# The second attention of an eight-stage network: keys projected once, a ones column beside V, outputs two steps later, and unsplit queries and masked keys in the scores

## The chip, the cores and the metric

The kernel runs on one core of one Trainium2 chip. The metric is device time in microseconds (us) for one launch, from the chip, as the median of three runs. Beside it stands one execution taken by the hardware profiler; its trace gives all rows below.

## The reference, cut to what matters

The network adds eight stages to its input `x` (8 x 128 tokens of 512 features), each on a layer-normed copy of `x`. The change is in the third stage, the second attention. Each of the eight batches has 128 queries and 128 keys of its own, with 32 query heads of 16 features that share 8 key and value heads:

```python
def _L1_xattn_ref(query, key, value, Wq, Wk, Wv, Wo):
    rep = NUM_HEADS // NUM_KV_HEADS                    # 32 // 8
    q = (query @ Wq).reshape(b, sq, NUM_HEADS, HEAD_DIM).transpose(0, 2, 1, 3)
    k = (key @ Wk).reshape(b, sk, NUM_KV_HEADS, HEAD_DIM).transpose(0, 2, 1, 3)
    v = (value @ Wv).reshape(b, sk, NUM_KV_HEADS, HEAD_DIM).transpose(0, 2, 1, 3)
    k = jnp.repeat(k, rep, axis=1)
    v = jnp.repeat(v, rep, axis=1)
    scores = jnp.einsum('bhqd,bhkd->bhqk', q, k) * HEAD_DIM ** (-0.5)
    probs = jax.nn.softmax(scores, axis=-1)
    out = jnp.einsum('bhqk,bhkd->bqhd', probs, v)
    return out.reshape(b, sq, DIM) @ Wo
...
x = x + _L1_xattn_ref(_layernorm(x, axis=-1), ctx_4096, ctx_4096, L1_xattn_Wq, L1_xattn_Wk, L1_xattn_Wv, L1_xattn_Wo)
```

The other stages are the same in both kernels.

## The kernel before, in words

The whole network is written as straight programs for the five engines, one block per stage, with semaphores between the engines. Each engine works through its own list in order. Most matrix products keep fp32 accuracy by splitting both operands into a high part (fp32r) and the rest: `mm3` (lines 54 to 59) issues three matmuls, high by high, high by low, low by high. A product of plain fp32 tiles is one call, which the trace shows as two matmul instructions, each with its weight load; a transpose is one.

`attn1_stage` (lines 811 to 1179) begins with a norm stage, which leaves the normed tokens transposed in `M.nT`, as a pair. The transposed context is there already, in `M.cT`. During the norm the sync engine issues the first loads (`prefetch`, line 843). Then comes a prologue: V is projected for all tokens (line 999), copied, turned and copied to `v`; the keys of the first turn are projected in two pieces of 512 tokens (lines 1002 and 1009), the queries in one (line 1003).

The stage goes through four turns ("chunks") of eight heads. A turn has its own 128 columns of the query and key weights, which the sync engine loads ahead (lines 918 to 924) and ACT and GpSimd split (`hi_w`, `lo_w`), and its own 128 rows of the output weights (`hi_o`, line 1108). In each turn there are eight steps, one for each batch of 128 tokens, so 32 steps in all. One block of the loop `run` (line 883) holds eight steps; three go through it as a hardware loop, the last is written out without what a further turn would need.

A head has 16 features, so four heads share 64 partitions. Keys are copied four times, each copy with the features of three heads set to zero by `head_mask` (`kM`, line 1042 for the high part on ACT, line 1129 for the low part on DVE). A score is then one product of 64 partitions, with the queries of four heads as weights and 4 x 128 masked keys as moving columns; two of these, `j` = 0 and 1, for the lower and the upper 64 partitions, give the scores of eight heads in PSUM banks 0 and 1 (line 950, through `mm3`).

In a step PE's list is (line 983): the scores of the next block; the turn of the normalised output of the block before (line 974); the eight transposes of the probabilities (line 958); half of a projection of a coming piece, where one is due (`piece_of`, line 895: of the keys or of the queries, lines 937 and 938); the output projection of the block before (line 981); the eight products of probabilities with V (line 968), whose V columns are picked by the turn's number. The scores wait for the exponentials of the block before, since they go into the same banks: `j` = 0 for the first four, `j` = 1 for all eight.

ACT (line 1057) splits the turned output (line 1055), takes the exponentials of the next block (line 1050, with the sum of each row through the accumulator), and copies the low half of the transposed probabilities (line 1065) between the two groups of four; after that the query and key copies. DVE (line 1148) takes the row maxima of the next block (line 1134), the low part of the turned output (line 1139), the copy of the high half of the transposes (line 1157), the addition to `x` (line 1144, with the next norm's statistics in the last turn, line 145), the reciprocal of the row sums (line 1162), the low parts of the keys, and the normalised output (line 1166).

Of the kernel before, what the change touches and what calls it, by code (L numbers as in the profile page):

```python
# [810 lines left out]
def attn1_stage(nc, M, A):  # L811
# [5 lines left out]

# [9 lines left out]
    with ExitStack() as ctx:  # L827
        S = Scope(nc, M, ctx, "a1")
        raw_v = S.sb("raw_v", [P, KC, P])
        raw_qk = S.sb("raw_qk", [P, KC, 2, P])  # L830
        raw_o = S.sb("raw_o", [P, D])
# [4 lines left out]
        def load_qk(sp, c):  # L836
            sp.dma_start(raw_qk[:], A["L1_xattn_Wqk"][bass.ds(c, 1)].rearrange("g p c w n -> (g p) c w n")
                         ).then_inc(s.qk_loaded, 16)

        def load_o(sp, c):  # L840
            sp.dma_start(raw_o[:], A["L1_xattn_Wo"][bass.ds(c, 1)].rearrange("g p n -> (g p) n")).then_inc(s.o_loaded, 16)
# [9 lines left out]
        w_qk = S.pair("w_qk", [P, KC, 2, P])  # L851
# [8 lines left out]
        sums = S.sb("sums", [P, 2, HEADS])  # L860
# [5 lines left out]
        s.vT_copied, s.v_turned = S.sems("vT_copied v_turned")  # L866
        s.v_copied, s.q_hi, s.k_hi, s.scored = S.sems("v_copied q_hi k_hi scored")
        s.max_ready, s.p_turned, s.o_made = S.sems("max_ready p_turned o_made")
        s.inverted, s.o_normed, s.o_turned, s.oT_hi = S.sems("inverted o_normed o_turned oT_hi")
        s.wk_split, s.wq_split, s.o_split, s.exped = S.sems("wk_split wq_split o_split exped", primed=True)  # L870
        s.pT_low_copied, s.pT_high_copied = S.sems("pT_low_copied pT_high_copied", primed=True)
        s.oT_split, s.q_made, s.k_made = S.sems("oT_split q_made k_made", primed=True)
        s.q_split, s.k_split, s.y_made, s.y_added = S.sems("q_split k_split y_made y_added", primed=True)
        [s.k_copied] = S.sems("k_copied", primed=True)
# [4 lines left out]
        O_TURNED = O[:, 2 * P:3 * P]  # L879
# [15 lines left out]
        def piece_of(c, b):  # L895

            t, k = b % NB, b // NB
            if t in (1, 2):
                return 0, 2 * k + 1, t - 1
            if t == 0:  # L900
                return 1, 2 * k + 1, 1
            if c is LAST:
                return None
            return {3: (1, 2 * k + 2, 0), 4: (1, 2 * k + 2, 1), 5: (0, 2 * k + 2, 0), 6: (0, 2 * k + 2, 1),
                    7: (1, 2 * k + 3, 0)}[t]

        def k_masks_of(c, b):

            t, k = b % NB, b // NB
            if t in (0, 1):  # L910
                return 2 * k + 1, ((0, 1), (2, 3))[t]
            if t in (4, 5) and c is not LAST:
                return 2 * k + 2, ((0, 1), (2, 3))[t - 4]
            return None, ()

        @block.sync
        def _(sp):
            with sp.Fori(1, CHUNKS) as c:

                sp.wait_ge(s.wk_split, primed(c, 1, 0))  # L920
                sp.wait_ge(s.wq_split, primed(c, 1, 0))
                load_qk(sp, c)
                sp.wait_ge(s.o_split, primed(c, 1, 0))
                load_o(sp, c)

        @block.tensor
        def _(pe):
            def project(c, w, piece, halves):

                made, read, weights = ((s.q_made, s.q_split, s.wq_split), (s.k_made, s.k_copied, s.wk_split))[w]  # L930
                tokens = slice(piece % 2 * HALF, (piece % 2 + 1) * HALF)
                if 0 in halves:
                    pe.wait_ge(weights, primed(c, 1, piece // 2 + 1))
                    pe.wait_ge(read, primed(c, 2, piece))
                for half in halves:
                    for k in (2 * half, 2 * half + 1):
                        last = mm3(pe, (Q_BANK, K_BANK)[w], part(w_qk, slice(None), k, w),
                                   part((M.nT, M.cT)[w], slice(None), k, tokens), k == 0, k == KC - 1)
                if 1 in halves:
                    last.then_inc(made, 1)  # L940

            def score(c, b):
                if b % 4 == 0:
                    piece = b // 4
                    pe.wait_ge(s.q_split, primed(c, 2, piece + 1))
                    pe.wait_ge(s.k_split, primed(c, 2 * QUAD, QUAD * (piece + 1)))
# [14 lines left out]
            def weigh_v(c, b):  # L961
                pe.wait_ge(s.oT_split, primed(c, NB, b))
                for h in range(HEADS):
                    if h % QUAD == 0:
                        pe.wait_ge(pT_copied[h // QUAD], primed(c, NB, b + 1))

                    first = (c + b // NB) * (2 * HD) + (h // QUAD) * HD
                    last = pe.matmul(O[:, h * HD:(h + 1) * HD], pT[:, h], v[:, b % NB, bass.ds(first, HD)],
                                     start=True, stop=True)
# [1981 lines left out]
```

## Time and profile before

| What | us |
|---|---|
| Median of 3 runs (2536.99 to 2541.54) | 2539.04 |
| The profiled execution's own time | 2541.11 |
| Its span, first to last instruction | 2539.3 |
| PE busy, share of the span | 2204.4 (87%) |
| DVE busy | 1572.0 (62%) |
| ACT busy | 1174.5 (46%) |
| GpSimd busy | 325.3 (13%) |

The mean granted clock of TensorE over the span was 0.929 of 2.4 GHz; at any moment it is either 2.4 or 1.2 GHz. The second attention, with its norm and its prologue, lies between 936 and 1186 us of the span. Busy times of matmuls overlap, since they are pipelined: the time from one start to the next says what one costs in a stream. Times in the rows are us from the start of the span unless marked ns; PE is TensorE's matmuls, PEld its weight loads, SPq the sync engine's queue.

### The profile page before, as it was taken

To read this page: it belongs to the slowest core of one execution; us is meant where nothing else is said; L and a number is where in the kernel's file an instruction comes from. 1 tells how busy PE (TensorE), PEld (TensorE's weight loads), DVE (VectorE), ACT (ScalarE), POOL (GpSimd) and SP (SyncE) were. 2 spreads that over 40 slices of the span, in tenths; PEclk is the share of its full clock that TensorE was granted. 3 is DMA by queue.
4 is the path that set the end of the run, shared out by engine and by line. 5 is a ranking of instruction groups with operands and counts; after the bars stand their busy time and mean duration, and the time that the engine had idled before them with its cause. 6 is when DMAs were issued, how large, how long until landed. Compare 5 with 4: busy or idle time off the path is not lost. (4 is left out here: it accounts for less than half of the span.)

```text
span 2539.3 us, 35552 instructions
## 1 busy us (share of the span) xinstructions
PE 2204.4 (87%) x12142; PEld 1853.9 (73%) x12142; DVE 1572.0 (62%) x3166; ACT 1174.5 (46%) x3576; POOL 325.3 (13%) x398
## 2 busy tenths in 40 slices
PE   4999999999699989997799999999999598177742
PEld 4888888888588867886688889888888477156621
DVE  5666666666533354666546556466467688984489
ACT  4655556655422226774245345354444326543333
POOL 1222222222100000000001011011100120010000
PEclk8999999999799998997899999999999799588976
DMA  4100111000011100000101001010000300002000
GB/s 150 42 18 27 42 43 42 19 24 1 25 50 50 50 17 21 13 4 26 59 26 34 18 26 34 18 42 17 30 4 1 116 21 1 0 1 96 6 1 33
DMA packets 25567, 79.39 MB, mean 31 GB/s; under 512 B 3392, under 2 KB 9280, under 8 KB 20032
## 3 DMA queue, kind: packets, MB, share of 16 engines
q1 hardware_dynamic: 25408, 77.31, 8.8%
q8 instruction: 95, 1.56, 0.3%
q14 instruction: 64, 0.52, 0.1%
HBM read 75.20 MB, written 2.10 MB: 30 GB/s over the span
## 5 line engine op out<-in xcount | busy, mean ns | idle before, releaser
L57 PE MATMUL banks<-m_nT_hi,a_w_q_hi 128*128 128x256 f32 x512 | 149.5, 292 | 5.1 <-DVE a_w_q_lo L1722 4.9
L59 PE MATMUL banks<-m_nT_hi,a_w_q_lo 128*128 128x256 f32 x512 | 144.3, 282 | 0.0
L58 PE MATMUL banks<-m_nT_lo,a_w_q_hi 128*128 128x256 f32 x512 | 144.0, 281 | 0.0
L1615 ACT ACTIVATE a_pT_hi<-banks 128x1024 fp32r<-128x1024 f32 x64 | 65.8, 1028 | 142.9 <-PE banks L1486 142.9
L516 ACT ACTIVATE a_probs<-a_probs,a_neg_max 128x128 f32<-128x128 f32 x256 | 99.8, 391 | 55.5 <-DVE a_neg_max L620 55.5
L1587 ACT ACTIVATE a_probs<-banks,a_neg_max 128x256 f32<-128x256 f32 x256 | 117.5, 478 | 9.7 <-DVE a_neg_max L1675 9.4
L1707 DVE TENSOR_TENSOR a_pT_lo<-banks,a_pT_hi 128x1024 fp32r<-128x1024 f32 x64 | 78.3, 1224 | 69.0 <-ACT a_pT_hi L1615 69.0
L57 PE MATMUL banks<-a_w_o_hi,a_oT_hi 128*128 128x512 f32 x288 | 115.8, 402 | 3.5 <-DVE a_oT_lo L637 1.9
L57 PE MATMUL banks<-a_w_q_hi,m_nT_hi 128*128 128x512 f32 x256 | 108.5, 424 | 10.9 <-DVE a_w_q_lo L580 9.4
L59 PE MATMUL banks<-a_w_o_hi,a_oT_lo 128*128 128x512 f32 x288 | 115.7, 402 | 0.0
L58 PE MATMUL banks<-a_w_o_lo,a_oT_hi 128*128 128x512 f32 x288 | 115.5, 401 | 0.0
L1505 PE MATMUL banks<-a_w_o_hi,a_oT_hi 128*128 128x512 f32 x256 | 101.7, 397 | 2.1 <-ACT a_oT_hi L1625 2.1
L1625 ACT ACTIVATE a_oT_hi<-banks 128x512 fp32r<-128x512 f32 x64 | 38.2, 597 | 140.8 <-PE banks L59 140.8
L57 PEld LDWEIGHTS banks<-m_nT_hi,a_w_q_hi 128*128 128x128 f32 x512 | 97.2, 190 | 8.2 <-DVE a_w_q_lo L1722 5.2
L59 PE MATMUL banks<-a_w_q_hi,m_nT_lo 128*128 128x512 f32 x256 | 101.9, 398 | 0.0
L58 PE MATMUL banks<-a_w_q_lo,m_nT_hi 128*128 128x512 f32 x256 | 101.9, 398 | 0.0
L1506 PE MATMUL banks<-a_w_o_lo,a_oT_hi 128*128 128x512 f32 x256 | 101.5, 396 | 0.0
L521 ACT ACTIVATE a_pT_hi<-banks 128x512 fp32r<-128x512 f32 x64 | 38.2, 597 | 135.6 <-PE banks L427 135.6
L58 PEld LDWEIGHTS banks<-m_nT_lo,a_w_q_hi 128*128 128x128 f32 x512 | 97.4, 190 | 2.8
L57 PE MATMUL banks<-m_nT_hi,f_w_gu_hi 128*128 128x512 f32 x224 | 89.6, 400 | 9.6 <-DVE f_w_gu_lo L787 9.6
L59 PEld LDWEIGHTS banks<-m_nT_hi,a_w_q_lo 128*128 128x128 f32 x512 | 97.2, 190 | 0.0
L1050 ACT ACTIVATE a_probs<-banks,a_neg_max 128x128 f32<-128x128 f32 x256 | 90.7, 376 | 5.9 <-DVE a_neg_max L1134 5.8
(451 smaller groups left out, 7047.1 us busy)
## 6 DMA issues: line engine op xcount, KB each, us to landing
a_raw_q<-in_L_xattn_Wq SPq DMA_DIRECT2D x16, 1024.0 KB, 4.8
a_raw_o<-in_L_xattn_Wo SPq DMA_DIRECT2D x16, 1024.0 KB, 4.9
f_raw_gu<-in_L_ffn_Wgu SPq DMA_DIRECT2D x7, 1024.0 KB, 5.0
a_raw_kv<-in_L_xattn_Wkv SPq DMA_DIRECT2D x12, 512.0 KB, 5.6
f_weights<-in_L_ffn_gate_up SPq DMA_DIRECT2D x22, 256.0 KB, 5.7
f_raw_d<-in_L_ffn_Wd SPq DMA_DIRECT2D x7, 512.0 KB, 3.7
f_weights<-in_L_ffn_down SPq DMA_DIRECT2D x11, 256.0 KB, 3.2
m_x<-in_x SPq DMA_DIRECT2D x1, 2048.0 KB, 8.5
```

The lines of the kernel that those rows point to most:

```text
L57: pe.matmul(out, sh, mh, start=first, stop=False)
L58: pe.matmul(out, sh, ml, start=False, stop=False)
L59: return pe.matmul(out, sl, mh, start=False, stop=last)
L516: act.activation(probs[:, h, :], probs[:, h, :], ACT.Exp, bias=neg_max[:, h:h + 1], accum_out=sums[:, h:h + 1]).then_inc(s.exped, 1)
L521: act.activation(pT[0][:], B_PT[:], ACT.Copy).then_inc(s.pT_hi, 1)
L1050: act.activation(probs[:, b % 2, n, :], scores[:, j, h, :], ACT.Exp, bias=neg_max[:, b % 2, n:n + 1], accum_out=sums[:, b % 2, n:n + 1]).t ...
L1505: pe.matmul(Y, oT[0][:, tile_of(h)], w_o[0][:, h], start=h == 0, stop=False)
L1506: pe.matmul(Y, oT[0][:, tile_of(h)], w_o[1][:, h], start=False, stop=False)
L1587: act.activation(probs[:, h, :], scores[:, h, :], ACT.Exp, bias=neg_max[:, h:h + 1], accum_out=sums[:, h:h + 1]).then_inc(s.exped, 1)
L1615: act.activation(pT[0][:], PT, ACT.Copy).then_inc(s.pT_hi, 1)
L1625: act.activation(oT[0][:], O, ACT.Copy).then_inc(s.oT_hi, 1)
L1707: dve.tensor_tensor(pT[1][:], PT, f32(pT[0][:]), ALU.subtract).then_inc(s.pT_split, 1)
```

## The change

There are five edits, all in the second attention.

- A turn takes other heads: one query head of each of the eight key heads, instead of eight query heads in a row. So all four turns use the same 128 key columns and the same V. The keys are projected in the prologue alone, in two pieces; their weights are picked in four strided pieces (`k_columns`), as are the query weights of each turn (`q_columns`). The rows of the output weights are picked to match.
- All weights are loaded during the norm: queries' and keys' in one load of 2 MB, the output's in eight loads of 128 KB. The sync engine has no program of its own in the stage any more.
- V gets a 17th column of ones for each head. The product of the probabilities with V gives the row sums in that column, and the exponentials have no accumulator.
- `qT` and `kM` are plain fp32, not pairs. A score half is one fp32 matmul. The copies are masked on DVE (`mask_k`), once for each piece.
- The order of a step changes. PE turns the output of the block before at the step's end and projects the output of the block two before. DVE normalises the output of the block before at the step's head. ACT copies the low half of the transposes ahead of all eight exponentials. Steps 0 and 1 are written out and the loop begins with step 2.

The diff, cut to its core (loads, tiles, loop, then PE, ACT and DVE):

```diff
-            load_qk(sp, 0)
+            sp.dma_start(raw_qk[:], A["L1_xattn_Wqk"].rearrange("g p c w n -> p g c w n")).then_inc(s.qk_loaded, 16)
             sp.dma_start(head_mask[:], A["head_mask"]).then_inc(s.mask_loaded, 16)
-            load_o(sp, 0)
+            rows = A["L1_xattn_Wo"].rearrange("g p n -> (g p) n").rearrange("(g j d) n -> g d j n", j=CHUNKS, d=HD)
+            for g in range(HEADS):
+                sp.dma_start(raw_o[g * HD:(g + 1) * HD], rows[g]).then_inc(s.o_loaded, 16)
...
-        v = S.sb("v", [P, NB, P])
-        qT = S.pair("qT", [P, TOK])
-        kM = S.pair("kM", [P, QUAD, TOK])
+        v = S.sb("v", [P, NB, HEADS, HD + 1])
+        qT = S.sb("qT", [P, TOK])
+        kM = S.sb("kM", [P, QUAD, TOK])
...
             with engine.Fori(0, LAST) as c:
-                for b in range(1, NB + 1):
+                for b in range(2, NB + 2):
                     step(c, b)
-            for b in range(1, NB):
+            for b in range(2, NB):
                 step(LAST, b)
...
             if t in (1, 2):
-                return 0, 2 * k + 1, t - 1
...
+                return 2 * k + 1, t - 1
+            if t in (5, 6) and c is not LAST:
+                return 2 * k + 2, t - 5
+            return None
...
-                    mm3(pe, M.bank[j], part(qT, rows, tile_of(b % NB)),
-                        part(kM, rows, slice(None), tile_of(b % NB)), True, True).then_inc(s.scored, 1)
+                    pe.matmul(M.bank[j], qT[rows, tile_of(b % NB)], kM[rows, :, tile_of(b % NB)],
+                              start=True, stop=True).then_inc(s.scored, 1)
...
             def weigh_v(c, b):
-                pe.wait_ge(s.oT_split, primed(c, NB, b))
+                if b:
+                    pe.wait_ge(s.o_normed, nth(c, NB, b))
...
-                    last = pe.matmul(O[:, h * HD:(h + 1) * HD], pT[:, h], v[:, b % NB, bass.ds(first, HD)],
-                                     start=True, stop=True)
+                    last = pe.matmul(O_HEADS[:, h], pT[:, h], v[:, b % NB, h], start=True, stop=True)
...
-            def step(c, b, first=False):
+            def step(c, b):
                 if steps_on(c, b):
                     score(c, b + 1)
-                if not first:
+                turn_p(c, b)
+                if b and piece_of(c, b):
+                    piece, half = piece_of(c, b)
+                    project_q(c, piece, (half,))
+                if b >= 2:
+                    project_out(c, b - 2)
+                weigh_v(c, b)
+                if b:
                     turn_o(c, b - 1)
-                turn_p(c, b)
-                if not first and piece_of(c, b):
-                    w, piece, half = piece_of(c, b)
-                    project(c, w, piece, (half,))
-                if not first:
-                    project_out(c, b - 1)
-                weigh_v(c, b)
...
-                    act.activation(probs[:, b % 2, n, :], scores[:, j, h, :], ACT.Exp, bias=neg_max[:, b % 2, n:n + 1],
-                                   accum_out=sums[:, b % 2, n:n + 1]).then_inc(s.exped, 1)
+                    act.activation(probs[:, b % 2, n, :], scores[:, j, h, :], ACT.Exp,
+                                   bias=neg_max[:, b % 2, n:n + 1]).then_inc(s.exped, 1)
...
+                if b >= 2:
+                    hi_oT(c, b - 2)
+                act.wait_ge(s.p_turned, nth(c, 2 * NB, 2 * b + 1))
+                if b:
+                    act.wait_ge(s.o_made, nth(c, NB, b))
+                act.activation(pT[:, 0:QUAD], PT[:, 0].rearrange("p (h q) -> p h q", q=P),
+                               ACT.Copy).then_inc(s.pT_low_copied, 1)
+                if b == 0:
+                    hi_k(1)
                 if steps_on(c, b):
                     exps(c, b + 1, 0)
...
                     exps(c, b + 1, 1)
-                if t == 0:
+                if t == 2 or t == 6 and c is not LAST:
+                    hi_q(c, piece_of(c, b)[0])
+                if t == 1:
                     hi_o(c, b // NB)
-                if t in (1, 3) and c is not LAST:
-                    hi_w(c, {1: 1, 3: 0}[t], b // NB + 1)
+                if t == 3 and c is not LAST:
+                    hi_wq(c, b // NB + 1)
...
+            def mask_k(piece):
+                dve.wait_ge(s.k_copied, piece + 1)
+                for j in range(QUAD):
+                    dve.tensor_scalar(kM[:, j, piece * HALF:(piece + 1) * HALF], k_raw[:], head_mask[:, j:j + 1],
+                                      None, ALU.mult).then_inc(s.k_masked, 1)
...
+            def normalize_o(c, b):
+                dve.wait_ge(s.o_made, nth(c, NB, b + 1))
+                dve.reciprocal(inv_sums[:], O_HEADS[:, :, HD]).then_inc(s.inverted, 1)
+                if b:
+                    dve.wait_ge(s.o_turned, nth(c, NB, b))
+                dve.wait_ge(s.inverted, nth(c, NB, b + 1))
+                dve.tensor_tensor(o_n[:].rearrange("p (h d) -> p h d", d=HD), O_HEADS[:, :, 0:HD],
+                                  inv_sums[:].unsqueeze(2).to_broadcast([P, HEADS, HD]), ALU.mult).then_inc(s.o_normed, 1)
+
+            def step(c, b):
+                if b:
+                    normalize_o(c, b - 1)
+                if b >= 2:
+                    lo_oT(c, b - 2)
                 if steps_on(c, b):
                     row_max(c, b + 1, 0)
                     row_max(c, b + 1, 1)
...
                 dve.tensor_copy(pT[:, QUAD:], PT[:, 1].rearrange("p (h q) -> p h q", q=P)).then_inc(s.pT_high_copied, 1)
...
+                if b == 0:
+                    mask_k(1)
+                if b >= 2:
+                    add_y(c, b - 2)
```

## Rows read from the trace of the kernel before

**Rows 1.** The page: busy time and share of each engine, instructions.

```profile
PE 2204.4 (87%) x12142; PEld 1853.9 (73%) x12142; DVE 1572.0 (62%) x3166; ACT 1174.5 (46%) x3576; POOL 325.3 (13%) x398
```

**Rows 2.** Windows: length, each engine's busy time, granted clock, DMA share, GB/s.

```profile
968.00:988.00 20.00, 17.57 (x78) 13.82 (x78) 9.01 (x17) 14.13 (x58) 2.20 (x2) 0.66 0.05 14
988.00:1140.00 152.00, 148.94 (x944) 124.88 (x945) 96.15 (x195) 110.59 (x468) 11.42 (x9) 0.97 0.04 11
1140.00:1186.00 46.00, 41.02 (x226) 33.96 (x224) 27.38 (x56) 22.11 (x104) 0.00 (x0) 0.75 0.00 1
1160.00:1168.00 8.00, 8.00 (x35) 6.92 (x34) 3.95 (x8) 3.66 (x18) 0.00 (x0) 0.50 0.00 1
```

**Rows 3.** Waits, 988 to 1140: us in total, times, longest.

```profile
ACT a_oT_hi L1055 <- PE banks L974: 39.3, 24, 3.1
...
PE banks L57 <- ACT a_probs L1050: 1.4, 6, 0.2
```

**Rows 4.** Timeline of PE, one step: start, length, instruction.

```profile
1117.38 0.51 PE L57 MATMUL banks<-a_kM_hi,a_qT_hi 64*128 64x512 f32 x2
...
1118.45 1.04 PE L958 MATMUL banks<-m_ident,a_probs 128*128 128x128 f32 x8
1119.24 0.47 PE L57 MATMUL banks<-m_nT_hi,a_w_qk_hi 128*128 128x512 f32 x1
...
1120.72 0.39 PE L57 MATMUL banks<-a_w_o_hi,a_oT_hi 128*128 128x512 f32 x1
...
1121.41 1.85 PE L968 MATMUL banks<-a_v,a_pT 128*128 x16
1123.20 0.51 PE L57 MATMUL banks<-a_kM_hi,a_qT_hi 64*128 64x512 f32 x2
```

**Rows 5.** Timeline: first score of step 2, last normalisation, last instruction.

```profile
987.93 0.50 PE L57 MATMUL banks<-a_kM_hi,a_qT_hi 64*128 64x512 f32 x2
...
1181.12 0.29 DVE L1166 TENSOR_TENSOR a_o_n<-banks,a_inv_sums 128x128 f32<-128x128 f32 x1 [1.71 <-PE banks L968]
...
1185.04 0.69 DVE L145 BATCH_NORM_STATS2 m_stats<-m_x 128x6 f32<-128x512 f32 x1
```

**Rows 6.** Timeline of PE in the last attention: plain fp32 matmuls.

```profile
2382.75 1.02 PE L2428 MATMUL banks<-a_features,a_pT 128*128 128x512 f32 x2
2383.61 1.05 PE L2404 MATMUL banks<-a_kT,a_qT 128*128 128x128 f32 x8
```

**Rows 7.** Timeline of DVE and ACT in one step.

```profile
1103.97 1.29 DVE L1134 TENSOR_REDUCE a_neg_max<-banks 128x4 f32<-128x512 f32 x2 [0.60 <-PE banks L59]
...
1104.70 0.37 ACT L1050 ACTIVATE a_probs<-banks,a_neg_max 128x128 f32<-128x128 f32 x1 [0.18 <-DVE a_neg_max L1134]
...
1105.06 0.36 ACT L1050 ACTIVATE a_probs<-banks,a_neg_max 128x128 f32<-128x128 f32 x1
...
1106.08 0.60 ACT L1065 ACTIVATE a_pT<-banks 128x512 f32<-128x512 f32 x1
```

**Rows 8.** Timeline of ACT in the second stage's norm.

```profile
681.10 8.47 ACT L272 ACTIVATE m_nT_hi<-banks,m_ln_w 128x128 fp32r<-128x128 f32 x32 [15.24 <-PE banks L255]
```

**Rows 9.** Issue of a load, its first use (timeline); DMA issues, us to landing.

```profile
936.98 0.43 SPq L837 DMA_DIRECT2D a_raw_qk<-in_L_xattn_Wqk  x1
...
950.46 1.14 ACT L1023 ACTIVATE a_w_qk_hi<-a_raw_qk 128x512 fp32r<-128x512 f32 x2
...
m_x<-in_x SPq DMA_DIRECT2D x1, 2048.0 KB, 8.5
```

**Rows 10.** Windows in the norm, PE with transposes alone.

```profile
940.00:942.00 2.00, 1.65 (x8) 1.65 (x9) 2.00 (x5) 0.50 (x1) 0.00 (x0) 0.50 0.44 150
944.00:946.00 2.00, 1.79 (x13) 1.28 (x12) 2.00 (x5) 1.68 (x3) 0.00 (x0) 0.93 0.00 0
```

**Rows 11.** Timeline of PE: scores that begin two steps without projection.

```profile
1160.00 0.80 PE L57 MATMUL banks<-a_kM_hi,a_qT_hi 64*128 64x512 f32 x2
...
1168.20 0.80 PE L57 MATMUL banks<-a_kM_hi,a_qT_hi 64*128 64x512 f32 x2
```

More of the change, by code:

```diff
@@ L926, in _, with q_columns, k_columns, project_k @@
+        def q_columns(w, chunk, c):
+            to_group, from_group = group_columns(w, chunk, 0)
+            return to_group, from_group[:, :, :, bass.ds(HD * c, HD)]
+        def k_columns(w, chunk):
+            to_group, from_group = group_columns(w, chunk, 1)
+            return to_group, from_group[:, :, :, 0:HD]
         @block.tensor
         def _(pe):
-            def project(c, w, piece, halves):
-                made, read, weights = ((s.q_made, s.q_split, s.wq_split), (s.k_made, s.k_copied, s.wk_split))[w]
+            def project_k(piece):
+                pe.wait_ge(s.wk_split, CHUNKS)
+                pe.wait_ge(s.k_copied, piece)
+                for k in range(KC):
+                    last = mm3(pe, K_BANK, part(w_k, slice(None), k),
+                               part(M.cT, slice(None), k, slice(piece * HALF, (piece + 1) * HALF)), k == 0, k == KC - 1)
+                last.then_inc(s.k_made, 1)
+            def project_q(c, piece, halves):
@@ L931, in project @@
                 tokens = slice(piece % 2 * HALF, (piece % 2 + 1) * HALF)
                 if 0 in halves:
-                    pe.wait_ge(weights, primed(c, 1, piece // 2 + 1))
-                    pe.wait_ge(read, primed(c, 2, piece))
+                    pe.wait_ge(s.wq_split, primed(c, CHUNKS, CHUNKS * (piece // 2 + 1)))
+                    if piece:
+                        pe.wait_ge(s.q_copied, nth(c, 2, piece))
                 for half in halves:
                     for k in (2 * half, 2 * half + 1):
-                        last = mm3(pe, (Q_BANK, K_BANK)[w], part(w_qk, slice(None), k, w),
-                                   part((M.nT, M.cT)[w], slice(None), k, tokens), k == 0, k == KC - 1)
+                        last = mm3(pe, Q_BANK, part(w_q, slice(None), k), part(M.nT, slice(None), k, tokens),
+                                   k == 0, k == KC - 1)
@@ L1008, in _ @@
                 last.then_inc(s.v_turned, 1)
-            project(0, 1, 1, (0, 1))
+            project_k(1)
             score(0, 0)
             pe.wait_ge(s.v_copied, 2)
-            step(0, 0, first=True)
+            pe.wait_ge(s.ones_made, 1)
+            step(0, 0)
+            pe.wait_ge(s.k_copied, 2)
+            step(0, 1)
             run(pe, step)
+            project_out(LAST, NB - 2)
             turn_o(LAST, NB - 1)
@@ L1032, in hi_q, with hi_k @@
                 act.wait_ge(s.q_made, primed(c, 2, piece + 1))
-                act.activation(qT[0][:, tokens], Q_BANK, ACT.Copy, scale=SCALE).then_inc(s.q_hi, 1)
-            def hi_k(c, piece, copies):
-                if 0 in copies:
-                    act.wait_ge(s.k_made, primed(c, 2, piece + 1))
-                    act.wait_ge(s.k_split, primed(c, 2 * QUAD, QUAD * piece))
-                    act.activation(k_raw[:], K_BANK, ACT.Copy).then_inc(s.k_copied, 1)
-                    act.wait_ge(s.k_copied, primed(c, 2, piece + 1))
-                for j in copies:
-                    act.activation(kM[0][:, j, piece % 2 * HALF:(piece % 2 + 1) * HALF], k_raw[:], ACT.Copy,
-                                   scale=head_mask[:, j:j + 1]).then_inc(s.k_hi, 1)
+                act.activation(qT[:, tokens], Q_BANK, ACT.Copy, scale=SCALE).then_inc(s.q_copied, 1)
+            def hi_k(piece):
+                act.wait_ge(s.k_made, piece + 1)
+                act.wait_ge(s.k_masked, QUAD * piece)
+                act.activation(k_raw[:], K_BANK, ACT.Copy).then_inc(s.k_copied, 1)
+                act.wait_ge(s.k_copied, piece + 1)
             def exps(c, b, j):
@@ L1083, in _ @@
                 act.activation(vT[:, half * HALF:(half + 1) * HALF], PT[:, half, :], ACT.Copy).then_inc(s.vT_copied, 1)
[L1084 to L1085 removed]
+            hi_k(0)
             hi_q(0, 0)
@@ L1092, in _ @@
             exps(0, 0, 1)
-            step(0, 0, first=True)
+            step(0, 0)
+            step(0, 1)
             run(act, step)
+            hi_oT(LAST, NB - 2)
             hi_oT(LAST, NB - 1)
```

176 lines of the change are left out of this document (68 added, 108 removed).

## The prediction

> **What bounds the kernel now.** I read the page's shares first, then the granted clock and busy time by stretch, then the waits of the stage that is changed, then TensorE's instructions there one by one. In the shares PE (TensorE) is busy for 87% of the span [rows 1], but that is a mean over eight stages; what this change is worth is read from the second attention alone. There the windows show PE busy for 148.9 of 152 us from 988 to 1140, VectorE (DVE) for 96 and ScalarE (ACT) for 111, with the clock at 0.97 [rows 2]. The waits of the same stretch say who is late: ACT stands 39.3 us in total in front of one PE transpose, while PE waited 1.4 us for the exponentials [rows 3]. So PE's own queue sets the time, and each piece of work taken out of it is time. ACT and DVE work that goes is worth nothing by itself; it matters only where PE would come to wait for it.
>
> One clean step of PE (a step is one block of 128 tokens in one of four turns) runs from 1117.38 to 1123.20, 5.82 us: scores and the turn of the output 1.07 (both score halves at once, "x2"), eight transposes of probabilities 0.79, half a projection 1.48, the output projection 0.69, eight products with V 1.79 [rows 4]. The loop is 32 such steps. Step 2 begins at 987.93, and the stage's last instruction begins at 1185.04 and takes 0.69 [rows 5].
>
> **The change part by part.**
>
> *Keys once.* Before, every turn projects its own keys. The first turn's two pieces lie ahead of the first score and stay; the six pieces of the other turns, 72 matmuls, leave the loop. At 1.48 us per six they are 12 half pieces, 17.8 us of PE [rows 4]. All copies, masks and splittings of keys on ACT and DVE in the loop go with them. Those steps also cost more than 5.82, because the copies keep the second half of the exponentials back and the score halves then run one after the other; I don't price that apart, since below I build the new loop up from a clean step.
>
> *Scores unsplit.* Each half was three passes over 512 columns and becomes one plain fp32 matmul. The nearest rows are the two passes of a 128x512 fp32 matmul in the last attention: from 2382.75 to the next at 2383.61, 0.86 us [rows 6]. Three fp32r passes take 0.69 (1120.72 to 1121.41), so a step grows by 0.17 us if both halves still run at once, as "x2" shows them [rows 4]. No row has a 64-row fp32 matmul: at worst they follow each other (1.72, another 0.86 a step), at best a 64-row pass takes half (0.43 less a step). I take 0.86, the row's own, with the overlap that the rows of the same shape show.
>
> *Ones column.* The products with V have 17 columns instead of 16, and the sum of the probabilities comes out of them. Sixteen passes of 16 columns take 1.79 us, 0.11 each, and a pass over 128 fp32 columns takes the same (eight in 1.05 us, 0.13 at most each) [rows 4, 6]; columns don't set it, so nothing is paid. The exponential loses its read of the accumulator: with it one starts 0.36 us after another [rows 7], and 128-column activations with a scale by partition and no accumulator follow at 8.47/32 = 0.26 [rows 8]. That is 0.8 us a step of ACT, off PE's path. The reciprocal now reads PSUM after the products; DVE has over a third of the stage free [rows 2].
>
> *Later outputs.* The turn of the output goes to the end of the next step, the output projection comes two steps late. The same instructions, moved; what it buys is that DVE's normalisation and both halves of the output have a step of time. The added wait (the products wait for the normalisation of the block before) has only the turn of the output behind it; DVE normalises at the head of the step, some 2 us before PE comes to it. At the end one more output is outstanding, and the reciprocal (about 0.3 us with its semaphore) joins the tail: 0.5 us.
>
> *Loads.* Four turns of weights come before the stage (2 MB instead of 0.5, and 1 MB in eight issues). 2 MB took 8.5 us to land; the first use stands at 950.46, 13 us after the issue of the keys' and queries' load at 936.98, with V's weights ahead of it [rows 9]. I cost it at nothing; if the load were 3 us late that is all it costs, since V's projection lies before the keys. SP is past its issues long before the norm ends. The eight small subtractions of weights on DVE (nearest: 0.26 for an ACT copy of that size [rows 8], some 2 us) lie beside V's projection. In the loop the query weights of the next turn are split after step 3, in four strided pieces on ACT and GpSimd, with two steps until PE wants them.
>
> *The sum.* A step with half a query projection: 5.82 + 0.17 = 5.99. A step without: 4.51. From step 2 on there are 13 and 17 of these: 77.9 + 76.7 = 154.6. Steps 0 and 1 lie in a start that the exponentials and a half clock govern (0.66 from 968 to 988 [rows 2]); I leave step 2 where it is. 987.9 + 154.6 + 0.5 + the tail's 4.6 (from the last normalisation, 1181.12, to 1185.7 [rows 5]) = 1147.6 against 1185.7: 38.1 us less, at full clock throughout.
>
> Do ACT and DVE keep up with 4.51? Two passes are done 1.02 us after the step's start [rows 6], and exponentials start 0.73 after the maxima: 1.8. But ACT first copies the low half of the transposes, which comes at about 1.6 (0.96 for the scores with their switch, 0.4 for four transposes, 0.25 until ACT sees them; an estimate) and holds ACT 0.5, so they start at 2.1 [rows 7]. Seven more at 0.26 [rows 8] and 0.4 for the last end at 4.4. It fits by 0.1 us; with 0.36 a piece it would be 5.1.
>
> *The clock.* It is not 1.0 throughout. Before, 0.97 and 0.75 of full speed in the two parts of the loop [rows 2] are about 9 and 23 us at the lower level (1.2 GHz), costing half of that, 16 us. These stretches came where PE's work was transposes, V products and half-height scores: from 1160 to 1168 it had 0.50 although PE was busy all the time. In a step without projection the new loop has 1.55 of 4.51 us of wide work, against 2.86 of 5.82. On the other side the idle gaps of the last turn's steps go. I charge as much of the loop as before: 16 x 155/198 = 12.5 us.
>
> So 38.1 - 12.5 = 25.6 us: 2541.1 for the profiled execution (span 2539.3) becomes 2515.5. That execution lies 2.1 us over the median of 2539.0; as a time I give 2514.
>
> The Trainium skill has a rule here that speaks against the change: "TensorE: Matmul & The Clock Gate", Part 4 on PE-mode transpose, says that the full clock does not engage in transpose mode, because transposes don't count as busy. By it the steps without projection would mostly go at 1.2 GHz, 2571 as worked out under rival 4. This trace disagrees: in the norm stage, where PE has transposes alone, the granted clock rose from 0.50 to 0.93 [rows 10]; so I leave rival 4 its low chance.
>
> **The rivals.**
>
> 1. *The clock stays full.* Without the idle gaps and with two-pass scores PE may never fall. For it: most clean steps with 2.86 us of wide work kept 1.0. Against: the last turn. 2541.1 - 38.1 = 2503. The Trainium skill, "TensorE: Matmul & The Clock Gate", section "Why this matters for your kernels", ties the loss of the full clock to long idle gaps of PE, of which the loop would have none: by it this rival is the case. The trace has a stretch at 0.50 without any gap [rows 2].
> 2. *ACT or DVE becomes the bound* in steps without projection. For it: the 0.1 us of room; in the last turn DVE also has the statistics. Steps of 5.1 to 5.3 instead of 4.51 give 10 to 13 us: 2528.
> 3. *The fp32 halves don't overlap*, or come apart because the second half's exponentials are late: 30 x 0.86 = 26 us, 2541, no change. Against: nothing but the overlap of the rows with fp32r data.
> 4. *Slower: the lower clock takes the loop.* A step without projection took 8.20 us at 0.50, 1160.00 to 1168.20 [rows 2, 11]; with the new scores about 8.5, 4.0 more than 4.51. All 17 give 68 us, 55 more than charged: 2571. It turns the gain into a loss from about 10 of the 17 on (12.5/4.0 are charged, 25.6/4.0 more). Against: two-pass fp32 work in the last attention, and transposes by themselves, hold or raise the clock.
>
> **How the numbers follow.** Forecast 45%, rival 1 20%, rival 2 17%, rival 3 10%, rival 4 8%. The range 2500 to 2534 holds the first three with a few us for the start; it leaves out most of 3 and 4. A change of 0.2%, 5 us, is about what can be told from none. Faster: 45 + 20 + 17 and a third of rival 3, 0.86. Same: most of the rest of 3, 0.07. Slower: rival 4, small parts falling under the point of turn, 0.07.
>
> **What would show it.** PE's steps of the loop alternate in pairs near 6.0 and 4.5 us; the two score halves stand as "x2" with 0.86 for two passes; the sum of waits of PE for exponentials stays under 10 us; keys' projections number 24 and none in the loop; the stage's last statistics begin near 1160. Score rows one after the other show rival 3, idle time of PE before scores rival 2, a clock near 0.7 from 988 on rival 4. The prediction is wrong if the first use of the weights waits for its load, or if the loop's mean step is over 6.

## The result, and the profile after

The changed kernel takes 2499.2 us (median of four runs, 2498.1 to 2502.4) against 2538.4 of the kernel before beside it: a ratio of 0.9846, 95% interval 0.9834 to 0.9859. That is 39 us less; 2514 was predicted, with a range that began at 2500. The profiled execution took 2502.35 us, 38.8 less than that of before (2541.11); its span is 2500.3.

The windows of the kernel after (columns as in [rows 2]) show where the forecast went wrong:

```profile
968.00:988.00 20.00, 18.76 (x77) 13.38 (x78) 8.45 (x18) 9.27 (x30) 1.26 (x1) 0.66 0.00 1
988.00:1140.00 152.00, 152.00 (x1009) 119.83 (x1007) 96.76 (x209) 92.46 (x313) 8.88 (x15) 1.00 0.00 1
1140.00:1186.00 46.00, 34.17 (x169) 29.87 (x169) 25.58 (x70) 10.80 (x23) 2.11 (x3) 0.74 0.10 35
...
1119.00:1134.00 15.00, 15.00 (x106) 11.57 (x105) 12.32 (x28) 9.08 (x31) 0.00 (x0) 1.00 0.01 2
```

From 988 to 1140 PE is busy in 152.00 of 152 us at clock 1.00, where before it had 0.97, and 0.75 behind that [rows 2]. Of the window from 1140 on only the first 1.6 us still belong to the loop's steps; what follows is the stage's tail and the next norm. The last line is a stretch of steps without any projection: 1.00 as well. The start (0.66) is as it was.

One step without projection in the timeline of PE, ACT and DVE (answers to [rows 4] and [rows 7]):

```profile
1013.04 1.13 PE L941 MATMUL banks<-a_kM,a_qT 64*128 64x512 f32 x4
1014.10 1.09 PE L949 MATMUL banks<-m_ident,a_probs 128*128 128x128 f32 x8
...
1014.87 0.60 ACT L1062 ACTIVATE a_pT<-banks 128x512 f32<-128x512 f32 x1 [1.45 <-PE banks L949]
...
1015.36 2.17 ACT L1048 ACTIVATE a_probs<-banks,a_neg_max 128x128 f32<-128x128 f32 x8
...
1015.74 1.85 PE L959 MATMUL banks<-a_v,a_pT 128*128 128x17 f32 x16
...
1017.67 1.13 PE L941 MATMUL banks<-a_kM,a_qT 64*128 64x512 f32 x4
```

The step is 4.63 us. Both score halves, four passes, start as one group and take 1.06 us until the transposes: they run side by side (one half alone takes 1.05 us, as the run with the halves apart shows below). The exponentials end at 1017.53 and the next scores start at 1017.67, so ACT is in time by 0.14 us. A step with half a query projection runs from 985.74 to 991.75, 6.01:

```profile
985.74 1.13 PE L941 MATMUL banks<-a_kM,a_qT 64*128 64x512 f32 x4
...
991.75 1.13 PE L941 MATMUL banks<-a_kM,a_qT 64*128 64x512 f32 x4
```

The waits from 988 to 1134 (answer to [rows 3]) hold no line of PE that waits for another engine; the largest of PE's is its weight loads' 0.76 us on average behind the scores, in which PE itself works:

```profile
PEld banks L949 <- issue: 20.5, 27, 0.8
```

The stage's ends are the first copy of V's weights and the last statistics (the latter answers to [rows 5]). The first line is the copy in the kernel before, the others are the kernel after:

```profile
949.92 0.63 ACT L1078 ACTIVATE a_w_v_hi<-a_raw_v 128x512 fp32r<-128x512 f32 x1 [2.63 <-PEq L94]
```

```profile
948.04 0.63 ACT L1077 ACTIVATE a_w_v_hi<-a_raw_v 128x512 fp32r<-128x512 f32 x1 [2.23 <-PEq L94]
...
1141.90 0.29 DVE L1147 TENSOR_TENSOR a_o_n<-banks,a_inv_sums 128x128 f32<-128x128 f32 x1
...
1147.52 0.69 DVE L145 BATCH_NORM_STATS2 m_stats<-m_x 128x6 f32<-128x512 f32 x1
```

With the last statistics of before at 1185.04 [rows 5] the stage went from 235.1 to 199.5 us, 35.6 less. The other 3.2 of the 38.8 lie outside it, 1.9 of them ahead of the stage (949.92 against 948.04). I don't explain them: two profiled executions of the kernel after differ by 1.4 us in span (2500.3 and 2501.7).

### The profile page after: what moved, and what is told of

The parts are those of the page before. It is cut to its first block and busy times, and to the rows that moved or that the text cites. A ratio compares the mean times of both kernels' runs of the same rounds, so it can differ in the third digit from the quotient of the medians.

```text
span 2500.3 us, 34877 instructions
## 1 busy us (share of the span) xinstructions
PE 2171.1 (87%) x12006; PEld 1816.3 (73%) x12006; DVE 1549.9 (62%) x3142; ACT 1128.4 (45%) x3294; POOL 319.5 (13%) x403
## 5 line engine op out<-in xcount | busy, mean ns | idle before, releaser
L57 PE MATMUL banks<-m_nT_hi,a_w_q_hi 128*128 128x256 f32 (+1 forms) x544 | 164.5, 302 | 4.8 <-DVE a_w_q_lo L1731 4.8
L59 PE MATMUL banks<-m_nT_hi,a_w_q_lo 128*128 128x256 f32 (+1 forms) x544 | 157.8, 290 | 0.0
L58 PE MATMUL banks<-m_nT_lo,a_w_q_hi 128*128 128x256 f32 (+1 forms) x544 | 157.5, 290 | 0.0
L57 PEld LDWEIGHTS banks<-m_nT_hi,a_w_q_hi 128*128 128x128 f32 x544 | 104.2, 191 | 8.6 <-DVE a_w_q_lo L1731 5.1
L58 PEld LDWEIGHTS banks<-m_nT_lo,a_w_q_hi 128*128 128x128 f32 x544 | 104.5, 192 | 3.7
L59 PEld LDWEIGHTS banks<-m_nT_hi,a_w_q_lo 128*128 128x128 f32 x544 | 103.9, 191 | 1.5
L1684 DVE TENSOR_REDUCE a_neg_max<-banks 128x4 f32<-128x1024 f32 x64 | 78.2, 1222 | 19.6 <-PE banks L59 18.9
```

What stands on the lines that cost most here:

```text
L57: pe.matmul(out, sh, mh, start=first, stop=False)
L58: pe.matmul(out, sh, ml, start=False, stop=False)
L59: return pe.matmul(out, sl, mh, start=False, stop=last)
L1684: dve.tensor_reduce(neg_max[:], scores, AX.X, ALU.max, negate=True).then_inc(s.max_ready, 1)
```

## The experiments

Theory 1 says that the clock stays full because PE never waits and the score halves run side by side. Theory 2 says that the two-pass fp32 scores hold it. Theory 3 credits one part alone with the gain, the keys or the exponentials without accumulator. Ratios are to the kernel before beside each run; one thousandth is 2.5 us. The last four rows were taken on another chip than the first eight.

| kernel | median, us | ratio | 95% interval |
|---|---|---|---|
| after, scores split again | 2497.3 | 0.9842 | 0.9821 to 0.9864 |
| after, score halves apart | 2622.6 | 1.0333 | 1.0312 to 1.0354 |
| after, accumulator back | 2514.5 | 0.9914 | 0.9896 to 0.9932 |
| after, outputs and low copy at the old places | 2518.6 | 0.9929 | 0.9912 to 0.9947 |
| before, second exponentials ahead of the copies | 2543.8 | 1.0027 | 1.0013 to 1.0042 |
| before, later outputs alone | 2537.1 | 1.0007 | 0.9990 to 1.0023 |
| before, keys once alone | 2530.7 | 0.9981 | 0.9968 to 0.9994 |
| before, keys once and later outputs | 2530.9 | 0.9972 | 0.9955 to 0.9988 |
| after, unchanged, again | 2501.5 | 0.9856 | 0.9842 to 0.9871 |
| after, low copy between the exponentials | 2529.8 | 0.9964 | 0.9951 to 0.9977 |
| after, second keys behind the first scores | 2493.5 | 0.9834 | 0.9821 to 0.9847 |
| the same with the scores split | 2490.7 | 0.9826 | 0.9809 to 0.9844 |

### Scores split again

```diff
-pe.matmul(M.bank[j], qT[rows, tile_of(b % NB)], kM[rows, :, tile_of(b % NB)], ...)
+mm3(pe, M.bank[j], part(qT, rows, tile_of(b % NB)), part(kM, rows, slice(None), tile_of(b % NB)), ...)
...
+dve.scalar_tensor_tensor(out=qT[1][:, tokens], ...)   # low parts of queries and keys
```

> The kernel after with the scores split again: queries and masked keys in a high and a low fp32r half, three passes a half instead of one fp32 matmul; the keys still once, the ones column and the later outputs stay. Theory 1 (order: the clock stays full because the two score halves run side by side and PE never waits, whatever the type): the scores of a step come down from 1.06 us to about 0.8, steps from 6.02 and 4.63 to about 5.8 and 4.4, 30 of them give 6 us: near 2493, granted clock 1.00 from 988 to 1140. Theory 2 (the two-pass fp32 scores are what holds the clock, since they keep PE busy with wide work): the clock falls again in the loop as before the change, 9 us or more at half speed, and the time is 2499 or above, to 2510. If the exponentials can't follow a step of 4.4: 2499, with PE idle ahead of the scores.

The window of this kernel, and a step without projection of its PE:

```profile
988.00:1140.00 152.00, 149.84 (x1080) 127.10 (x1078) 104.21 (x222) 92.67 (x313) 8.92 (x15) 1.00 0.00 1
```

```profile
991.22 0.51 PE L57 MATMUL banks<-a_kM_hi,a_qT_hi 64*128 64x512 f32 x2
...
992.13 1.09 PE L950 MATMUL banks<-m_ident,a_probs 128*128 128x128 f32 x8
...
995.70 0.50 PE L57 MATMUL banks<-a_kM_hi,a_qT_hi 64*128 64x512 f32 x2
```

The clock stays at 1.00 without one fp32 score: theory 2 falls. The step is 4.48 against 4.63, so the single fp32 call costs 0.15 us a step and is not what the change gains by. Over the whole kernel the two can't be told apart (their intervals overlap).

### Score halves apart

```diff
-if steps_on(c, b):
-    score(c, b + 1)
-turn_p(c, b)
+for j in range(2):
+    if steps_on(c, b):
+        score(c, b + 1, (j,))
+    turn_p(c, b, (j,))
```

> The kernel after with PE's order of one step changed: first half of the scores, four transposes, second half of the scores, four transposes, so that the halves can't run side by side. Nothing is added. At full clock the pair goes from 1.06 us to two times 0.86: 0.7 to 0.9 a step with a further switch of shape, 30 steps, 21 to 27 us: 2520 to 2526. Theory 1 (side by side holds the clock): on top of it the clock falls to 0.5 in part of the loop, as in the steps with serial halves before the change: 2533 to 2570. Theory 2 (fp32 passes hold it): the clock stays at 1.00 and the time at 2520 to 2526.

Two windows of this kernel, and a step without projection at full clock:

```profile
1160.00:1168.00 8.00, 8.00 (x27) 5.83 (x26) 2.86 (x6) 1.56 (x6) 0.00 (x0) 0.50 0.00 0
988.00:1140.00 152.00, 152.00 (x542) 99.45 (x542) 54.94 (x111) 53.48 (x173) 4.64 (x9) 0.64 0.00 0
```

```profile
1116.50 1.12 PE L941 MATMUL banks<-a_kM,a_qT 64*128 64x512 f32 x2
1117.55 0.66 PE L949 MATMUL banks<-m_ident,a_probs 128*128 128x128 f32 x4
1118.14 1.12 PE L941 MATMUL banks<-a_kM,a_qT 64*128 64x512 f32 x2
1119.19 0.66 PE L949 MATMUL banks<-m_ident,a_probs 128*128 128x128 f32 x4
...
1122.32 1.12 PE L941 MATMUL banks<-a_kM,a_qT 64*128 64x512 f32 x2
```

The same instructions in another order make the kernel 3.3% slower than before the change, (1.0333 - 0.9846) x 2536 = 123 us over the kernel after. At full clock the step is 5.82 instead of 4.63: 30 x 1.2 = 36 us, more than the 21 to 27 expected, since a half alone takes 1.05 us, as long as both together. The other 87 us are the clock: 0.64 with PE busy in 152.00 of 152 us. What rival 4 of the prediction feared, a loop that goes mostly at half clock, can thus be had with these very instructions; what brings it on here is their order. Theory 1 set the time too low (2570 at most), and theory 2 had excluded the fall of the clock.

The Trainium skill, "TensorE: Matmul & The Clock Gate", section "Why this matters for your kernels", ties the loss of the full clock to long idle gaps of PE. Here there is none from 1160 to 1168, and the clock is 0.50; the measurement decides.

### Accumulator back

```diff
 act.activation(probs[:, b % 2, n, :], scores[:, j, h, :], ACT.Exp, bias=neg_max[:, b % 2, n:n + 1],
+               accum_out=sums[:, b % 2, n:n + 1])
```

> The kernel after with the sum by the accumulator put back on each exponential (its result unused; the ones column stays). ACT's eight exponentials go from 2.17 us to about 2.9. Both theories: a step without projection is then set by copy, exponentials, next scores: 4.63 to about 5.4, 17 of them 13 us; steps with projection (6.02) hide it: about 2512. Theory 1 also has the clock fall, since PE stands idle 0.8 us a step and the halves come apart: 2515 to 2530. If it stays at 2499, ACT had more room than the prediction's 0.1 us.

Its window, its longest wait of PE, and two score groups of its PE:

```profile
988.00:1140.00 152.00, 152.00 (x920) 116.76 (x919) 89.57 (x190) 102.24 (x494) 8.89 (x15) 0.97 0.00 0
```

```profile
PEld banks L942 <- ACT a_probs L1049: 4.8, 14, 0.4
```

```profile
1035.34 1.13 PE L942 MATMUL banks<-a_kM,a_qT 64*128 64x512 f32 x4
...
1039.97 1.78 PE L942 MATMUL banks<-a_kM,a_qT 64*128 64x512 f32 x4
```

0.9914 - 0.9846 is 17 us; 2514.5 lies between the 2512 expected without falls of the clock and the 2515 at which theory 1 began. In 14 steps the second half of the scores waits for its exponentials, and the pair takes 1.78 instead of 1.13. The clock falls three times, each time in a step that begins with such a pair; behind the other such pairs it stays. So the 0.1 us of room for ACT was right, and the ones column is what leaves it.

### Outputs at the old places

```diff
+turn_o(c, b - 1)
 turn_p(c, b)
...
-project_out(c, b - 2)
+project_out(c, b - 1)
 weigh_v(c, b)
-turn_o(c, b - 1)
...
+exps(c, b + 1, 0)        # ScalarE: ahead of the low copy, no longer behind it
...
+normalize_o(c, b)        # VectorE: at the end of its own step
```

> The kernel after with the outputs at the old places: the turn of the output ahead of the transposes, the output projection one step late, the normalisation at the end of its own step, and the copy of the low probabilities between the exponentials' halves. In steps without projection PE then waits for the low half of the output (0.42 us before the change) and for the low probabilities (0.36): 17 x 0.8 = 14 us: 2513 at full clock. Theory 1 has the clock fall there too, as in the last turn before the change: 2515 to 2535. Theory 2: 2513 at clock 1.00. If it is 2499 to 2502, moving the outputs bought nothing.

Its window, and the output projection in a step without projection:

```profile
988.00:1140.00 152.00, 146.28 (x904) 110.78 (x904) 86.81 (x185) 83.20 (x281) 8.87 (x15) 0.97 0.00 0
```

```profile
1038.52 0.50 PE L57 MATMUL banks<-a_w_o_hi,a_oT_hi 128*128 128x512 f32 x1 [0.44 <-DVE a_oT_lo L1131]
```

21 us over the kernel after (0.9929 to 0.9846): the steps without projection take 5.46, and from 988 to 1140 the clock falls in three places although the halves run together in every step. Gaps alone do it, too. This edit also puts the low copy back between the exponentials, and a later run shows that this move alone costs 27 us. So the 21 us are not the price of the outputs; no run takes the outputs back with the copy left where it is.

### One part alone in the kernel before

Three runs put single parts into the kernel before, and one puts two.

```diff
-    exps(c, b + 1, 1)          # was behind hi_q, hi_k
+exps(c, b + 1, 1)
 hi_q(c, ...)
 hi_k(c, ...)
```

> The kernel before with one move on ScalarE: the second half of the exponentials goes ahead of the copies of queries and keys instead of behind them; all work stays. In the trace of before the steps with such copies took 6.1 to 8.6 us against 5.82 for a clean one: 2.8 over three times, 0.9 twice, 1.2 three times, 0.3 and less for the rest, 14 us in all, and the three of 8.6 held the stretches at half clock up to 1140. Theory 1 (side by side): the halves run together again, the clock is 1.00 up to 1140, and the time falls by 8 to 14 us: 2524 to 2530. Theory 2 (fp32 passes hold the clock): the falls of the clock stay, since the passes are the same; only the waits of the second half go, 4 to 7 us: 2531 to 2534. If the moved copies come too late for the next piece's scores, a part comes back as waits of PE for the keys.

The halves do run together here, but the time rises. The timeline of its PE shows what came instead:

```profile
991.09 0.73 PE L57 MATMUL banks<-a_kM_hi,a_qT_hi 64*128 64x512 f32 x2 [0.41 <-DVE a_qT_lo L1122]
...
1006.67 0.33 PE L974 MATMUL banks<-m_ident,a_o_n 128*128 128x128 f32 x1 [1.29 <-DVE a_o_n L1166]
```

The copies, now late, hold back DVE's normalisation and the low part of the queries, PE waits for both, and the clock falls among these gaps (0.93 from 988 to 1140). None of the gains expected came. So this run doesn't settle what the side-by-side halves alone would bring to the old kernel; that stays open.

```diff
-turn_o(c, b - 1); turn_p(c, b); ...; project_out(c, b - 1); weigh_v(c, b)
+turn_p(c, b); ...; project_out(c, b - 2); weigh_v(c, b); turn_o(c, b - 1)
```

> The kernel before with the later outputs alone: normalisation at the head of the next step, the turn of the output at its end, the output projection two steps late (and the copy of the next turn's key weights one step later to fit). In a step with projection PE did not wait for outputs, so nothing is bought there. In the last turn's steps without projection (5.7 to 8.2 us) PE no longer waits 0.43 for the low half of the output: six or seven times 0.4 to 1.4 us, 3 to 10 us: 2528 to 2535. Theory 1: the serial halves of the key steps stay, and with them the falls of the clock at 1033, 1060 and 1111. Theory 2: the same. What the run tells is how much of the gain of 39 the moved outputs have alone.

Nothing, where 3 to 10 us were expected: the interval holds 1. In the last turn the wait only moves, PE now stands up to 1.18 us for the low copy (at 1144.88). A clean step even grows from 5.82 to 5.90, and the steps of 8.56 with held-back exponentials are there still, twice.

```diff
-return {3: (1, 2 * k + 2, 0), 4: (1, 2 * k + 2, 1), 5: (0, 2 * k + 2, 0), ...}[t]
+return {5: (0, 2 * k + 2, 0), 6: (0, 2 * k + 2, 1)}.get(t)     # queries only
```

> The kernel before with the keys' projections, copies and splittings of turns 1 to 3 left out: all turns use the first turn's keys, so what is computed is not the reference (weights of later turns are still loaded and split). 72 matmuls, 17.8 us of PE, leave the loop, and the key steps' delays with them (14 us). But 17 steps are then without projection in the old order, where PE waits for the low half of the output and the low probabilities, and where the accumulator's exponentials take 2.9 us: a step without projection took 5.72 in the last turn, hardly less than 5.82 with one, and more where the clock fell (8.20). Theory 1 (order): the keys alone bring 14 us or less, 2524 to 2538, and the clock falls more often than before. Theory 3 (the gain is the keys, the rest adds little): 2538 - 32 = 2506.

5 us of 39. Its PE in a step without projection, and its window:

```profile
1014.70 0.51 PE L57 MATMUL banks<-a_kM_hi,a_qT_hi 64*128 64x512 f32 x2
...
1015.77 1.04 PE L952 MATMUL banks<-m_ident,a_probs 128*128 128x128 f32 x8
1017.24 0.50 PE L57 MATMUL banks<-a_w_o_hi,a_oT_hi 128*128 128x512 f32 x1 [0.44 <-DVE a_oT_lo L1133]
...
1018.56 1.95 PE L962 MATMUL banks<-a_v,a_pT 128*128 x16 [0.35 <-ACT a_pT L1059]
...
1020.44 0.50 PE L57 MATMUL banks<-a_kM_hi,a_qT_hi 64*128 64x512 f32 x2
```

```profile
988.00:1140.00 152.00, 143.28 (x885) 117.35 (x884) 80.72 (x175) 93.93 (x443) 10.17 (x8) 0.89 0.04 11
```

1.48 us of work have gone and the step is still 5.74: the projection had covered the waits for the output's low half and for the low copy. From start to start the transposes now take 1.47 (0.79 in [rows 4]), the output projection 1.32 (0.69) and the products with V 1.88 (1.79), 1.40 more in all: the step is nearly back at its old length. The clock is 0.89 where it was 0.97.

> The kernel before with both parts at once, the later outputs and the keys of turns 1 to 3 left out (later turns use the first turn's keys); scores in fp32r halves and exponentials with the accumulator stay. PE's queue would allow 5.82 and 4.34 a step. With the accumulator the exponentials set a step without projection: 5.2 as measured in the kernel after with the accumulator put back, some with the halves apart and the clock down. 17 x 0.8 = 14 us over that queue: 2508 to 2518. Theory 1 also has the clock fall in a few places. If it comes to 2495, the ones column bought nothing.

With the outputs late as well it is 7 us of 39, and 2508 to 2518 was expected. Its profiled execution is 12 us longer than the median, so only the pattern counts: PE no longer waits for outputs but up to 1.17 us for the low copy, which stands behind four exponentials with accumulator.

```profile
1020.78 1.95 PE L963 MATMUL banks<-a_v,a_pT 128*128 x16 [1.17 <-ACT a_pT L1062]
```

### The copy between the exponentials

The kernel after, unchanged, ran beside this one and the next two.

> The kernel after, unchanged, as the measure for the three that run beside it. Every theory expects about 39 us less than before.

```diff
+exps(c, b + 1, 0)
 act.wait_ge(s.p_turned, nth(c, 2 * NB, 2 * b + 1))
 act.activation(pT[:, 0:QUAD], PT[:, 0]..., ACT.Copy)
-exps(c, b + 1, 0)
 exps(c, b + 1, 1)
```

> The kernel after with one move on ScalarE: the copy of the low probabilities stands between the two halves of the exponentials, as before the change, not ahead of both. No accumulator, outputs late, keys once. In the trace of the version with keys once, later outputs and the accumulator, PE waited 12.9 us for this copy and a step without projection took 5.90. Theory 1 (the gain of the keys is only paid out when ACT's order lets PE run through): the copy can begin only when four exponentials after the first maxima are done, some 2.9 us into the step, and PE wants it at 2.7 and needs 0.6 for it: 0.6 to 0.9 a step without projection, 17 of them, 10 to 15 us over the kernel after, more if the clock falls. Theory 3 (the exponentials without accumulator are what pays the keys out, the order is nothing): within 3 us of the kernel after.

A step without projection at full clock, then the timeline across a step's end where the clock falls, and windows:

```profile
1091.52 1.13 PE L941 MATMUL banks<-a_kM,a_qT 64*128 64x512 f32 x4
...
1097.14 1.13 PE L941 MATMUL banks<-a_kM,a_qT 64*128 64x512 f32 x4
```

```profile
1045.11 0.61 ACT L1064 ACTIVATE a_pT<-banks 128x512 f32<-128x512 f32 x1
...
1045.78 2.31 PE L959 MATMUL banks<-a_v,a_pT 128*128 128x17 f32 x16 [0.72 <-ACT a_pT L1064]
...
1048.32 2.08 PE L941 MATMUL banks<-a_kM,a_qT 64*128 64x512 f32 x4
```

```profile
988.00:1140.00 152.00, 146.13 (x880) 110.27 (x880) 82.53 (x177) 81.09 (x273) 8.87 (x15) 0.93 0.00 0
...
1048.00:1051.00 3.00, 3.00 (x9) 1.27 (x9) 1.36 (x4) 0.28 (x1) 0.84 (x3) 0.50 0.00 0
```

One move of one instruction costs 27 us ((0.9964 - 0.9856) x 2537), of the 37 that the change has on this chip. PE waits 0.72 for the copy; a step goes from 4.63 to 5.62, 17 x 1.0 = 17 us; and the clock goes from 1.00 to 0.93, which is 0.07 x 2 x 152 = 21 us at half speed, 10 us of cost. The score halves stay together ("x4") in every step from 988 to 1140, so the waits alone bring the clock down here. Theory 3 falls: with the copy between them, the exponentials without accumulator (0.9964) bring no more than the old kernel with keys once and later outputs has with the accumulator (0.9972).

### A faster start

```diff
-project_k(1)
 score(0, 0)
+project_k(1)
```

> The kernel after with one move on TensorE: the projection of the second half of the keys stands behind the first scores instead of ahead of them, so that PE has work (2.8 us) while the first maxima and exponentials are made; before, it stood idle 2.04 us there and then went to half clock from about 970 to 984. At least the 2 us of idle time go: 2497. If the clock also stays full, as theory 1 has it where PE doesn't wait and the halves are not apart, half of the 13.8 us at half clock come back: 2499 - 2 - 7 = 2490. If the table load and the exponentials set the start: 2499.

> Both at once: scores in three fp32r passes (steps of 5.85 and 4.48 instead of 6.02 and 4.63 in its trace) and the second keys behind the first scores. Beside the kernel with the move alone this shows what the split is worth: 13 x 0.17 + 17 x 0.15 = 4.8 us less, minus up to 1.7 for the masking and splitting of the first keys. Beside the kernel after: 5 to 12 us less, 2487 to 2494.

The windows of the start, each from 18.6 us behind the first copy of V's weights on: the kernel after beside it, the move alone, the move with the split:

```profile
968.00:988.00 20.00, 17.96 (x71) 12.23 (x67) 8.12 (x17) 8.88 (x29) 1.27 (x1) 0.66 0.00 1
```

```profile
963.30:983.30 20.00, 19.75 (x109) 14.20 (x107) 10.09 (x22) 11.15 (x36) 1.27 (x1) 0.91 0.00 1
```

```profile
965.30:985.30 20.00, 19.75 (x109) 15.90 (x107) 10.50 (x21) 14.12 (x43) 1.37 (x1) 0.83 0.00 1
```

The move brings 8 us over the kernel after (2501.5 to 2493.5; each of its runs is under each of the other's), between the two amounts expected, 6.2 of them inside the stage by the traces (from V's first copy to the last statistics 193.3 us, 944.73 to 1138.03, where the kernel after beside it takes 199.5): PE's gap of 2 us is filled, and the clock goes from 0.66 to 0.91. With the split the stage takes 191.7 us and the kernel 2490.7, the fastest of all; against the move alone that is 3 us, inside the intervals.

## Why the prediction missed

**The step that failed is the clock.** "I charge as much of the loop as before: 16 x 155/198 = 12.5 us" should have been nothing: the granted clock of the loop is 1.00. I had taken the stretches at half clock for a matter of the kind of work (transposes, V products, half-height scores) and so carried them over. The runs put order in its place. The same kinds of work hold 1.00 where PE has no gap and the halves run side by side, and lose it where the halves are apart (0.64, no gap), where PE waits 0.72 for a copy (0.93), or 0.44 for an output (0.97). The prediction had both observations in hand, the held-back halves and the last turn's gaps, and gave the case without them 20%. In the kernel before the three falls up to 1140 lie in steps like this one, whose second score half was held back; the window around it (columns as in [rows 2]) has a clock of 0.83:

```profile
1031.02 0.50 PE L57 MATMUL banks<-a_kM_hi,a_qT_hi 64*128 64x512 f32 x1
...
1032.22 0.50 PE L57 MATMUL banks<-a_kM_hi,a_qT_hi 64*128 64x512 f32 x1 [0.24 <-ACT a_probs L1050]
```

```profile
1028.00:1038.00 10.00, 9.76 (x50) 7.99 (x48) 5.03 (x10) 9.02 (x35) 1.27 (x1) 0.83 0.09 26
```

This is not the whole rule. In the same trace three more steps with a held-back half (from 1006.26, 1084.05 and 1134.87) and two single waits of 0.81 us (up to 989.71 and 1041.39) leave the clock at 1.00. Which of such places bring it down stays open.

**Rival 1 is what happened.** Its saving of 38.1 us was to be 2503 for the profiled execution; it took 2502.35. This nearness is partly luck, since inside the stage the saving is 35.6.

**The keys' 17.8 us** are right as a sum and wrong as a part: 12 x (6.02 - 4.63) = 16.7 us here, 5 alone in the old kernel. Two things that the prediction gave no price of their own, the ones column and the place of ACT's copy, let the keys pay: taking the accumulator back costs 17 us, moving the copy back 27, together more than the whole change has, so the gains of the parts don't add up. The prediction did see that a step would be 5.1 with the accumulator (5.27 measured), but it costed each edit beside a PE that never waits and did not say what each would be worth alone. What the later outputs are worth in the new kernel is not shown: alone they bring the old one nothing, and the run that takes them back takes the copy back too.

**Scores**: 0.17 a step was predicted, 0.15 to 0.17 measured (4.63 against 4.48, 6.02 against 5.85), and the fp32 halves do run together. So rival 3 is out. The Trainium skill, "TensorE: Matmul & The Clock Gate", Part 3 "Packing small matmuls — row/col tiling", has matmuls on different rows of the array run at the same time; the trace agrees, 1.05 us for one half, 1.06 for both.

**Steps**: 6.02 and 4.63 for 5.99 and 4.51, 13 x 0.03 + 17 x 0.12 = 2.4 us more. **The tail** is 6.3 us (1141.90 to 1148.2) instead of 5.1. The other way, the sum charged the last step with next scores that it doesn't have, 1.06 us. With these three 38.1 becomes 35.6, what the stage saved. The last statistics, expected near 1160, begin at 1147.52. **ACT's room** of 0.1 us is 0.14, so rival 2 is out, but only just. **Loads**: the keys' weights were used at once behind V's, no wait.

## What to carry to other kernels

Work taken from the engine that sets the time pays only if the next chain is already shorter than the new step; write down that chain, and what each edit is worth alone, before adding terms up. In this kernel, with few wide products in a step, the order of the work decided over TensorE's clock: keep half-height matmuls in pairs, and let no copy that its next product needs stand behind work that could follow it. A wait that recurs in every such step cost twice here, once as time and once as clock (17 and 10 us for the copy).

## Not expected

An order of PE with the same instructions and no idle time cost 123 us, 87 of them by the clock (0.64 for 1.00). And a half-height fp32 pair of passes takes as long alone (1.05 us) as two such pairs together (1.06), so that halves one after the other lose twice, the overlap and the clock.
